# Fewer start loads, split work moved between VectorE and GpSimd, and another order on ScalarE in a gated cross-attention block

## The chip, the cores and the metric

One Trainium2 chip, all 8 cores, one batch element on each; the cores exchange nothing. The metric is the device time in microseconds of the slowest core, median of several executions.

## The reference, cut to what matters

Per core: `x` and `ctx` are 128 x 512, 32 heads of 128, everything float32.

```python
h   = layernorm(x)                                   # no weights
xn  = rmsnorm(h) * ln_weight                         # ln_weight: 512
q, k, v = xn @ w_q.T, ctx @ w_k.T, ctx @ w_v.T       # w_*: 4096 x 512, 32 heads of 128
s   = q @ k.T + position_bias                        # per head, 128 x 128
p   = softmax(where(mask, s, -inf))
att = h + concat_heads(p @ v) @ w_out.T              # w_out: 512 x 4096
x1  = x + tanh(g_xattn) * att
out = x1 + tanh(g_ffn) * (layernorm(x1) @ (w_ffn * w_scale).T + ffn_bias)
```

## The kernel before, in words

The 32 heads are worked in 8 groups of 4. A group needs four weight units of 1 MB (128 partitions x 4 x 512): its queries Q, keys K, values V, and rows O of the output projection. `unit_order` (L34) gives the order of the stream: K0 V0 Q0 K1 Q1 V1 O0, then per group Q, K, V and the O of the group before. SyncE (SP) issues the whole stream in that order into a ring of 8 raw slots (`load_unit`, L270). A unit is issued when the unit eight places before it has been consumed: for a K when its product is done, for a V, Q or O when its low half is made. Position biases (256 KB a group) go on the same queue, and late in it, behind K7, the FFN scale and bias, spread over 128 partitions (L299, L300). ScalarE issues the start loads: `ctx`, `x`, LN weight row, identity, mask and the two gates (L573 to L578).

TensorE takes float32 as it is for K, Q0, Q1, V0, scores and attention. For the V, Q and O units of later groups it multiplies a pair instead: ScalarE rounds the weights to a high half (`round_unit`, L512, one instruction of 128 x 1024 per half unit; V1 and O0 in four of 128 x 512, `FINE`), and VectorE (`vector_lo`, L646) or GpSimd (`pool_lo`, L846) subtracts it from the raw weights, which gives the low half. `made_by_pool` (L242) says who makes which part: before, GpSimd the second half of every Q, V and O, and parts 1 and 3 of V1 and O0. Per chunk of 128 rows `products` (L333) does three matmuls (high x high, high x low, low x high), 12 a unit; it waits for the low half of that chunk.

All five engines run in an order written out by hand, and each engine is in order: a wait holds up all that stands behind it. TensorE's loop for groups 2 to 6 (L470) is

```python
project_queries(g); project_keys(g, [0, 1]); turn_queries(g); turn_probs(g - 1)
project_keys(g, [2, 3]); attend(g - 1)
project_values(g, [0, 1]); scores(g); project_values(g, [2, 3]); project_out(g - 1)
```

`turn_queries` transposes what ScalarE's `copy_queries` has copied, `scores` waits for ScalarE's `copy_keys`, `attend` for VectorE's copy of the transposed probabilities, `project_out(g - 1)` for both halves of the attention output (`attention_hi` on ScalarE, `attention_lo` on VectorE). ScalarE per group: queries, V (in groups 4 to 6: V, queries), O, keys, attention, next Q, then `exps`, which wait for VectorE's `bias_scores` (bias, mask and row maximum), then `copy_values`. VectorE per group: V, transposed probabilities, transposed queries, O, attention, next Q, `bias_scores`, `normalize_probs`. GpSimd: V, O, next Q, `mask_pos`. The start is a warm-up of 13 matmuls, K0, one matmul that spreads the LN weight row over the partitions (L449), V0, the transposes of `xn`, Q0. Group 7 and the tail (L482 on) are alike before and after.

Of the kernel before, what the change touches and what calls it, by code (L numbers as in the profile page):

```python
# [30 lines left out]
MEANS = 2  # L31

# [29 lines left out]
def build_program():  # L62
# [7 lines left out]
    mask = given("mask", [P, P], U8)  # L70
    gates_in = given("gates", [2])
    pos_bias = given("pos_bias", [G, P, HG, P])
    ln_weight = given("ln_weight", [1, D])
    stream = given("weights", [len(UNITS), P * 4 * N])
    ffn_scale = given("ffn_scale", [1])
    ffn_bias = given("ffn_bias", [D])
    identity = given("identity", [P, P])
    out = nc.dram_tensor("out", [P, D], F32, kind="ExternalOutput").ap()

    with ExitStack() as stack:  # L80
# [58 lines left out]
        ln_row = sb("ln_row", [1, D])  # L139
        ones_row = sb("ones_row", [1, P])  # L140
        bias_row = sb("bias_row", [P, D])
        ident = sb("ident", [P, P])
        mask_u8 = sb("mask_u8", [P, P], U8)
        mask_add = sb("mask_add", [P, P])
        gates = sb("gates_sb", [P, 2])
        tanhs = sb("tanhs", [P, 2])
        scale_col = sb("scale_col", [P, 1])
# [13 lines left out]
        ln_landed = sem("ln_landed")  # L161
        ln_spread = sem("ln_spread")
        ident_landed = sem("ident_landed")
        mask_landed = sem("mask_landed")
        gates_landed = sem("gates_landed")
        scale_landed = sem("scale_landed")
# [102 lines left out]
        def _(sp):  # L269
# [38 lines left out]
        def _(pe):  # L308
# [57 lines left out]
            def turn(bank, tiles, turned):  # L366
                for n, tile in enumerate(tiles):
                    last = nc.tensor.transpose(bank[:, n * P:(n + 1) * P], tile, ident[:, :])  # L368
# [10 lines left out]
            def turn_probs(g, pairs=range(2)):  # L379
                for pair in pairs:  # L380
                    pe.wait_ge(probs_ready, g + 1 + (pair if g == LAST else 0))
                    if g >= 1:
                        pe.wait_ge(attn_ready, 2 * g - 1 + pair)
                    turn(attn_banks[pair], [probs[:, 2 * pair + n, 0:P] for n in range(2)], p_turned)
# [67 lines left out]
            pe.wait_ge(ident_landed, 16)  # L452
# [15 lines left out]
            project_out(0)  # L468

# [41 lines left out]
        def _(act):  # L511
# [63 lines left out]
            act.dma_start(ln_row[:, :], ln_weight).then_inc(ln_landed, 16)  # L575
            act.dma_start(ident[:, :], identity).then_inc(ident_landed, 16)
            act.dma_start(mask_u8[:, :], mask).then_inc(mask_landed, 16)
            act.dma_start(gates[:, :], gates_in.partition_broadcast(P)).then_inc(gates_landed, 16)  # L578
# [10 lines left out]
            act.wait_ge(gates_landed, 16)  # L589
            nc.scalar.activation(tanhs[:, :], gates[:, :], ACT.Tanh).then_inc(tanh_ready, 1)  # L590
            copy_values(0)
            for g in range(1, G):
                if g == 1:
                    exps(0)
                    copy_keys(1)
                if g == LAST:
                    for c in range(HG):
                        center_last(c)
                if g in (2, 3, LAST):
                    copy_queries(g)  # L600
                round_unit(("V", g))
                if g not in (1, 2, 3, LAST):
                    copy_queries(g)
                if 1 < g < LAST:
                    round_unit(("O", g - 1))
                if g == LAST - 1:
                    mean_last(0)
                    mean_last(1)
                if g > 1:
                    copy_keys(g)  # L610
                attention_hi(g - 1)
                if g == 1:
                    round_unit(("O", 0))
                if g == LAST - 1:
                    mean_last(2)
                    mean_last(3)
                if g < LAST:
                    round_unit(("Q", g + 1))
                    exps(g)
                    copy_values(g)  # L620
# [16 lines left out]
        def _(dve):  # L637
# [87 lines left out]
            def inverse_std(at):  # L725
# [23 lines left out]
            dve.wait_ge(ln_spread, 1)  # L749
            nc.vector.scalar_tensor_tensor(out=xn[:, :], in0=h[:, :], scalar=rstd[:, 1:2], in1=q_bank[:, :],  # L750
                                           op0=ALU.mult, op1=ALU.mult).then_inc(xn_ready, 1)
            dve.wait_ge(mask_landed, 16)
            nc.vector.tensor_scalar(mask_add[:, :], mask_u8[:, :], -MASKED, MASKED,
                                    ALU.mult, ALU.add).then_inc(mask_ready, 1)
            dve.wait_ge(x_turned, 1)
            nc.vector.tensor_copy(xT_f32[:, :, :], heads(turn_bank)).then_inc(xT_copied, 1)
# [6 lines left out]
            vector_lo(("V", 1), 0)  # L763
            copy_queries(1)
            vector_lo(("V", 1), 2)
# [163 lines left out]
```

## Time and profile before

| what | value |
|---|---|
| median of 3 executions | 145.13 us (144.14 to 146.01) |
| the profiled execution's own time | 145.71 us |
| its span on the slowest core (core 4) | 144.2 us |
| spans of the 8 cores | 140.8 to 144.2 us |
| busy share on core 4: TensorE, VectorE, ScalarE, GpSimd | 93%, 60%, 58%, 51% |
| weights and biases streamed | 37.23 MB on SyncE's queue, 0.61 MB on ScalarE's |

The time is that of the slowest core, so a stretch counts as far as it is on that core, and a gain on another counts only until core 4 is overtaken. The share of busy time hides that the stages differ: the ramp until about 44 us, the groups of 14.65 us after it, and a tail of some 26 us behind the first keys of group 7. Microseconds in the rows are from the span's start, unless the view says otherwise.

### The profile page before, as it was taken

To read this page: it belongs to the slowest core of one execution; us is meant where nothing else is said; L and a number is where in the kernel's file an instruction comes from. 1 tells how busy PE (TensorE), PEld (TensorE's weight loads), DVE (VectorE), ACT (ScalarE), POOL (GpSimd) and SP (SyncE) were. 2 spreads that over 40 slices of the span, in tenths; PEclk is the share of its full clock that TensorE was granted. 3 is DMA by queue.
4 is the path that set the end of the run, shared out by engine and by line. 5 is a ranking of instruction groups with operands and counts; after the bars stand their busy time and mean duration, and the time that the engine had idled before them with its cause. 6 is when DMAs were issued, how large, how long until landed. Compare 5 with 4: busy or idle time off the path is not lost.

```text
span 144.2 us, 2831 instructions; the slowest of 8 cores (140.8 to 144.2 us)
## 1 busy us (share of the span) xinstructions
PE 133.4 (93%) x823; PEld 112.2 (78%) x823; DVE 86.5 (60%) x139; ACT 83.7 (58%) x174; POOL 72.9 (51%) x38
## 2 busy tenths in 40 slices
PE   4893999999979999999999999999999999989691
PEld 1373569997649988998889888988899889868680
DVE  1055031356863994299556749594556669995683
ACT  0412070193928964587486757585899497797310
POOL 0000031125892899079927899939371670148400
PEclk9999689999999999999999999999999999999999
DMA  1997999999999999999999999999999996100002
GB/s 61 237 292 194 309 344 348 317 317 347 339 317 280 363 315 373 311 310 341 331 327 315 351 355 344 335 339 339 334 314 201 270 306 250 48 0 0 0 2 73
DMA packets 9809, 38.02 MB, mean 264 GB/s; under 512 B 1473, under 2 KB 1857, under 8 KB 7106
## 3 DMA queue, kind: packets, MB, share of 16 engines
q1 hardware_dynamic: 9072, 37.23, 80.1%
q10 hardware_dynamic: 722, 0.61, 1.8%
q8 instruction: 7, 0.11, 0.3%
q14 instruction: 8, 0.07, 0.2%
HBM read 37.57 MB, written 0.26 MB: 262 GB/s over the span
## 4 chain that ended last, share of the span: by engine, by line
PE 60%; SPq 15%; DMA 9%; DVE 5%; POOL 4%; issue 4%; DVEq 1%; ACT 1%; ACTq 0%; POOLq 0%
PE k_bank L314 15%; SPq L283 14%; DMA raw<-weights 9%; PE attn_bank L403 4%; POOL w_lo L849 4%; PE out_bank L337 4%; PE out_bank L340 4%; PE out_bank L339 4%; PE q_bank L337 4%; PE q_bank L339 4%; PE score_bank L393 4%; PE q_bank L340 4%; PE v_bank L340 3%; PE v_bank L339 3%; PE v_bank L337 3%
## 5 line engine op out<-in xcount | busy, mean ns | idle before, releaser
L849 POOL TENSOR_TENSOR w_lo<-raw,w_hi 128x1024 fp32r<-128x1024 f32 (+1 forms) x23 | 58.8, 2573 | 38.3 <-ACT w_hi L518 38.2
L518 ACT ACTIVATE w_hi<-raw 128x1024 fp32r<-128x1024 f32 (+1 forms) x46 | 42.6, 976 | 3.5 <-DMA raw<-weights 3.3
L649 DVE TENSOR_TENSOR w_lo<-raw,w_hi 128x1024 fp32r<-128x1024 f32 (+1 forms) x23 | 35.9, 1565 | 8.5 <-ACT w_hi L518 8.1
L314 PEld LDWEIGHTS k_bank<-ctx_f,raw 128*128 128x128 f32 x256 | 30.4, 192 | 2.4 <-issue 1.8
L314 PE MATMUL k_bank<-ctx_f,raw 128*128 128x128 f32 x256 | 31.5, 276 | 0.6 <-DMA ctx_f<-ctx_T 0.6
L543 ACT ACTIVATE probs<-masked_scores,neg_max 128x129 f32<-128x129 f32 x32 | 12.5, 393 | 22.9 <-DVE neg_max L673 22.9
L855 POOL TENSOR_TENSOR masked_pos<-pos,mask_add 128x512 f32<-128x512 f32 x8 | 10.3, 1290 | 22.7 <-DMA pos<-pos_bias 22.7
L337 PE MATMUL v_bank<-w_hi,ctxT_hi 128*128 128x512 f32 x28 | 12.2, 436 | 0.0
L337 PE MATMUL out_bank<-w_hi,attnT_hi 128*128 128x512 f32 x28 | 11.5, 411 | 0.2
L340 PE MATMUL v_bank<-w_hi,ctxT_lo 128*128 128x512 f32 x28 | 11.1, 397 | 0.0
L340 PE MATMUL out_bank<-w_hi,attnT_lo 128*128 128x512 f32 x28 | 11.1, 396 | 0.0
L339 PE MATMUL out_bank<-w_lo,attnT_hi 128*128 128x512 f32 x28 | 11.1, 395 | 0.0
L339 PE MATMUL v_bank<-w_lo,ctxT_hi 128*128 128x512 f32 x28 | 11.1, 395 | 0.0
L337 PE MATMUL q_bank<-w_hi,xT_hi 128*128 128x512 f32 x24 | 9.6, 402 | 0.7 <-POOL w_lo L849 0.6
L339 PE MATMUL q_bank<-w_lo,xT_hi 128*128 128x512 f32 x24 | 9.6, 398 | 0.0
L688 DVE COPY pT<-attn_bank 128x256 f32<-128x256 f32 x16 | 6.0, 417 | 5.9 <-PE attn_bank L368 5.9
L678 DVE RECIPROCAL recips<-sums 128x4 f32<-128x4 f32 (+1 forms) x9 | 1.6, 173 | 13.3 <-ACT probs L543 13.3
L340 PE MATMUL q_bank<-w_hi,xT_lo 128*128 128x512 f32 x24 | 9.5, 396 | 0.0
L403 PE MATMUL attn_bank<-pT,v_sb 128*128 128x128 f32 x64 | 8.5, 276 | 0.0
L393 PEld LDWEIGHTS score_bank<-kT,qT 128*128 128x128 f32 x60 | 7.7, 192 | 0.8 <-issue 0.4
L393 PE MATMUL score_bank<-kT,qT 128*128 128x128 f32 x60 | 8.1, 276 | 0.2 <-issue 0.2
L403 PEld LDWEIGHTS attn_bank<-pT,v_sb 128*128 128x128 f32 x64 | 7.9, 192 | 0.4 <-issue 0.4
(120 smaller groups left out, 200.0 us busy)
## 6 DMA issues: line engine op xcount, KB each, us to landing
raw<-weights SPq DMA_DIRECT2D x21, 1024.0 KB, 21.5
raw<-weights SPq DMA_DIRECT2D x18, 512.0 KB, 15.4
raw<-weights SPq DMA_DIRECT2D x12, 256.0 KB, 13.3
pos<-pos_bias SPq DMA_DIRECT2D x8, 256.0 KB, 18.3
ctx_f<-ctx_T ACTq DMA_DIRECT2D x1, 256.0 KB, 5.7
x_sb<-x ACTq DMA_DIRECT2D x1, 256.0 KB, 7.4
bias_row<-ffn_bias SPq DMA_DIRECT2D x1, 256.0 KB, 21.3
out<-h SPq DMA_DIRECT2D x2, 128.0 KB, 1.7
```

What stands on the lines that cost most here:

```text
L283: sp.dma_start(raw[:, slot, at, :].rearrange("p c n -> p (c n)"), rows[n]).then_inc(landed[slot][n], 16)
L314: end = nc.tensor.matmul(bank[:, n * P:(n + 1) * P], raw[:, INDEX[unit] % RAW_SLOTS, n, c * P:(c + 1) * P], tokens[:, c, :], start=c == 0, ...
L337: nc.tensor.matmul(bank[:, :], rows[0][:, c, :], w_hi[:, slot, c, :], start=first and c == 0, stop=False)
L339: nc.tensor.matmul(bank[:, :], rows[0][:, c, :], w_lo[:, slot, c, :], start=False, stop=False)
L340: end = nc.tensor.matmul(bank[:, :], rows[1][:, c, :], w_hi[:, slot, c, :], start=False, stop=last and c == C - 1)
L393: last = nc.tensor.matmul(bank[:, n * P:(n + 1) * P], qT[:, n, :], kT[:, n, :], start=True, stop=True)
L403: last = nc.tensor.matmul(attn_banks[pair][:, n * P:(n + 1) * P], v_sb[:, g % 2, 2 * pair + n, :], pT[:, 2 * pair + n, :], start=True, sto ...
L518: nc.scalar.activation(hi, landed_f32, ACT.Copy).then_inc(hi_pieces, 1)
L543: last = nc.scalar.activation(probs[:, n, :], masked_scores[:, n, :], ACT.Exp, bias=neg_max[:, n:n + 1], accum_out=sums[:, n:n + 1])
L649: nc.vector.tensor_tensor(lo, landed_f32, hi.bitcast(F32), ALU.subtract).then_inc(lo_vector, 1)
L849: nc.gpsimd.tensor_tensor(lo, landed_f32, hi.bitcast(F32), ALU.subtract).then_inc(lo_pool, 1)
L855: nc.gpsimd.tensor_tensor(masked_pos[:, g % 2], pos[:, g % 2], mask_add[:, :].unsqueeze(1).to_broadcast([P, HG, P]), ALU.add).then_inc(pos ...
```

## The change

- **Start loads.** Identity, mask (bytes seen as floats), LN weight by column, gates and FFN scale come as one array `table` of 128 x 168 floats on ScalarE's queue; the FFN bias as one row of 512 floats behind it. The five separate loads and the two late ones on SyncE's queue go.
- **LN weight.** The matmul that spread the row (L449) goes; the weight is multiplied in, per partition, where the transposed `xn` is copied out of PSUM.
- **FFN bias.** One matmul of the ones row with the bias row, behind `project_out(0)`, puts it into an attention bank; ScalarE copies it out times tanh of the gate, in place of GpSimd's multiply; `turn_probs(1)` waits for that copy before its second pair.
- **Low halves.** VectorE alone makes those of V1, O0, Q2 and of O1, O2, O3 (the O worked in groups 2 to 4); GpSimd keeps the second half of V2 on, of Q3 on, and of O4 on as before, and does the third `mask_pos` early.
- **ScalarE's order.** In groups 2 to 4: queries, V, keys, attention, then O, then next Q. Groups 5 to 7 as before. In group 1 the parts of O0 stand around the attention halves.
- **VectorE's order.** In groups 2 to 4 the attention's low half ahead of O; in group 1 V1's and O0's parts in the order in which TensorE takes them.

```diff
         def made_by_pool(unit, n):
-            if unit in FINE:
-                return n % 2 == 1
-            if unit == ("V", LAST):
+            kind, g = unit
+            if kind == "F":
+                return True
+            if unit in (("V", 1), ("O", 0), ("Q", 2), ("V", LAST)):
                 return False
-            return n == (0 if unit == ("O", LAST - 1) else 1) or unit == F
+            if unit == ("O", LAST - 1):
+                return n == 0
+            if g - (kind == "Q") + (kind == "O") > LATE:      # LATE = 4
+                return n == 1
+            return n in {"V": (1,), "O": (), "Q": (1,)}[kind]
...
 # SyncE
-                if unit == ("K", LAST):
-                    sp.dma_start(scale_col[:, :], ffn_scale.partition_broadcast(P)).then_inc(scale_landed, 16)
-                    sp.dma_start(bias_row[:, :], ffn_bias.partition_broadcast(P)).then_inc(bias_landed, 16)
...
 # TensorE
-            project_keys(0, [0, 1])
-            pe.wait_ge(ones_set, 2)
-            pe.wait_ge(ln_landed, 16)
-            nc.tensor.matmul(q_bank[:, :], ones_row[:, :], ln_row[:, :], start=True, stop=True).then_inc(ln_spread, 1)
-            project_keys(0, [2, 3])
+            project_keys(0)
...
             project_out(0)
+            pe.wait_ge(bias_landed, 16)
+            pe.wait_ge(ones_set, 2)
+            nc.tensor.matmul(attn_banks[1][:, :], ones_row[:, :], bias_in[:, :], start=True, stop=True).then_inc(
+                bias_spread, 1)
...
 # ScalarE, group 1 and groups 2 to 6
+            exps(0)
+            copy_keys(1)
+            round_unit(("V", 1))
+            round_unit(("O", 0), [0])
+            attention_hi(0)
+            round_unit(("O", 0), [1, 2, 3])
+            round_unit(("Q", 2))
+            exps(1)
+            copy_values(1)
+            act.wait_ge(bias_spread, 1)
+            act.wait_ge(tanh_ready, 1)
+            nc.scalar.activation(bias_row[:, :], attn_banks[1][:, :], ACT.Identity,
+                                 scale=tanhs[:, 1:2]).then_inc(gated_bias_ready, 1)
+            for g in range(2, LAST):
+                if g <= LATE:
+                    copy_queries(g)
+                    round_unit(("V", g))
+                    copy_keys(g)
+                    attention_hi(g - 1)
+                    round_unit(("O", g - 1))
+                else:
+                    round_unit(("V", g))
+                    copy_queries(g)
...
+                round_unit(("Q", g + 1))
+                exps(g)
+                copy_values(g)
...
 # VectorE
-            nc.vector.scalar_tensor_tensor(out=xn[:, :], in0=h[:, :], scalar=rstd[:, 1:2], in1=q_bank[:, :],
-                                           op0=ALU.mult, op1=ALU.mult).then_inc(xn_ready, 1)
+            nc.vector.tensor_scalar(xn[:, :], h[:, :], rstd[:, 1:2], None, ALU.mult).then_inc(xn_ready, 1)
...
-            nc.vector.tensor_copy(xT_f32[:, :, :], heads(turn_bank)).then_inc(xT_copied, 1)
+            nc.vector.tensor_tensor(xT_f32[:, :, :], heads(turn_bank), ln_cols.unsqueeze(2).to_broadcast([P, C, P]),
+                                    ALU.mult).then_inc(xT_copied, 1)
...
             vector_lo(("V", 1), 0)
+            vector_lo(("V", 1), 1)
             copy_queries(1)
+            copy_turned_probs(0)
             vector_lo(("V", 1), 2)
+            vector_lo(("V", 1), 3)
+            vector_lo(("O", 0), 0)
+            attention_lo(0)
+            vector_lo(("O", 0), 1)
+            vector_lo(("O", 0), 2)
+            vector_lo(("O", 0), 3)
+            bias_scores(1)
+            vector_lo(("Q", 2), 0)
+            vector_lo(("Q", 2), 1)
+            normalize_probs(1)
+            for g in range(2, LAST):
+                if g <= LATE:
+                    vector_lo(("V", g), 0)
+                    copy_turned_probs(g - 1)
+                    copy_turned_queries(g)
+                    attention_lo(g - 1)
+                    vector_lo(("O", g - 1), 0)
+                    vector_lo(("O", g - 1), 1)
+                    vector_lo(("Q", g + 1), 0)
+                    bias_scores(g)
+                    normalize_probs(g)
...
 # GpSimd
-            for unit in FINE:
-                pool_lo(unit, 1)
-                pool_lo(unit, 3)
+            mask_pos(2)
...
-            pool.wait_ge(bias_landed, 16)
-            pool.wait_ge(tanh_ready, 1)
-            nc.gpsimd.tensor_tensor(bias_row[:, :], bias_row[:, :], tanhs[:, 1:2].to_broadcast([P, D]),
-                                    ALU.mult).then_inc(gated_bias_ready, 1)
```

## Rows read from the trace of the kernel before

**Rows 1.** Spans of cores with the mean granted clock (1 is 2.4 GHz).

```profile
core 1: 142.8 us, clock 1.000
core 4: 144.2 us, clock 0.988
```

**Rows 2.** Timeline of core 4, TensorE: start, us, instruction, count, idle before.

```profile
44.57 0.60 PE L314 MATMUL k_bank<-ctx_f,raw 128*128 128x128 f32 x4
...
73.88 1.95 PE L314 MATMUL k_bank<-ctx_f,raw 128*128 128x128 f32 x16
...
88.87 1.95 PE L314 MATMUL k_bank<-ctx_f,raw 128*128 128x128 f32 x16
```

**Rows 3.** Timeline of core 4, TensorE in the ramp.

```profile
9.15 1.12 PE L449 MATMUL q_bank<-ln_row,ones_row 1*128 1x512 f32 x2
...
14.47 2.80 PE L328 MATMUL v_bank<-raw,ctx_f 128*128 128x512 f32 x4 [2.22 <-DMA raw<-weights]
...
28.14 3.74 PE L314 MATMUL q_bank<-xT_f,raw 128*128 128x128 f32 x32
...
43.10 0.47 PE L337 MATMUL q_bank<-w_hi,xT_hi 128*128 128x512 f32 x1 [0.60 <-POOL w_lo L849]
```

**Rows 4.** Timeline of core 0, TensorE: V0, and the scores of group 2.

```profile
12.94 1.95 PE L328 MATMUL v_bank<-raw,ctx_f 128*128 128x512 f32 x4 [0.76 <-DMA raw<-weights]
...
49.24 1.02 PE L393 MATMUL score_bank<-kT,qT 128*128 128x128 f32 x7 [0.66 <-ACT kT L524]
```

**Rows 5.** Windows of core 4: stretch, busy by engine, clock, DMA share, GB/s.

```profile
10.00:14.00 4.00, 2.25 (x17) 1.86 (x16) 2.05 (x7) 1.00 (x3) 0.00 (x0) 1.00 0.84 198
14.00:20.00 6.00, 5.53 (x12) 2.81 (x13) 1.17 (x3) 0.96 (x2) 0.00 (x0) 0.72 0.98 316
20.00:32.00 12.00, 12.00 (x108) 11.89 (x107) 4.08 (x7) 5.43 (x16) 3.02 (x3) 1.00 1.01 330
...
109.00:117.00 8.00, 8.00 (x41) 6.60 (x40) 4.49 (x8) 5.98 (x18) 3.77 (x2) 1.00 1.00 245
```

**Rows 6.** The same window of core 2, and core 4's DMA packets in it.

```profile
10.00:14.00 4.00, 4.00 (x22) 2.67 (x22) 2.25 (x9) 1.00 (x3) 0.00 (x0) 1.00 0.99 348
...
DMA packets 388, 0.79 MB, mean 198 GB/s; under 512 B 193, under 2 KB 194, under 8 KB 388
```

**Rows 7.** VectorE by form on core 4: count | busy, mean ns | idle before.

```profile
L649 DVE TENSOR_TENSOR w_lo<-raw,w_hi 128x1024 fp32r<-128x1024 f32 x19 | 32.5, 1713 | 8.0 <-ACT w_hi L518 7.7
L688 DVE COPY pT<-attn_bank 128x256 f32<-128x256 f32 x16 | 6.0, 417 | 5.9 <-PE attn_bank L368 5.9
...
L696 DVE TENSOR_TENSOR attnT_lo<-attn_bank,attnT_hi 128x256 fp32r<-128x256 f32 x14 | 5.3, 414 | 1.6 <-ACT attnT_hi L553 1.6
...
L670 DVE TENSOR_TENSOR masked_scores<-score_bank,masked_pos 128x512 f32<-128x512 f32 x7 | 4.8, 680 | 2.0 <-PE score_bank L393 2.0
```

**Rows 8.** The low halves on VectorE, ns min/median/max; the page's group of ScalarE's rounding.

```profile
L649 DVE TENSOR_TENSOR w_lo<-raw,w_hi x23: 693/1226/2847, 31.0 to 128.8; 128x1024 fp32r<-128x1024 f32 x19, 128x512 fp32r<-128x512 f32 x4
...
L518 ACT ACTIVATE w_hi<-raw 128x1024 fp32r<-128x1024 f32 (+1 forms) x46 | 42.6, 976 | 3.5 <-DMA raw<-weights 3.3
```

**Rows 9.** Timelines of core 4, VectorE and GpSimd.

```profile
30.24 0.69 DVE L679 TENSOR_TENSOR probs<-probs,recips 128x512 f32<-128x512 f32 x1
...
48.88 2.13 DVE L649 TENSOR_TENSOR w_lo<-raw,w_hi 128x1024 fp32r<-128x1024 f32 x1
...
96.35 1.21 DVE L649 TENSOR_TENSOR w_lo<-raw,w_hi 128x1024 fp32r<-128x1024 f32 x1
...
47.46 9.15 POOL L849 TENSOR_TENSOR w_lo<-raw,w_hi 128x1024 fp32r<-128x1024 f32 x3 [3.26 <-ACT w_hi L518]
...
96.88 2.94 POOL L849 TENSOR_TENSOR w_lo<-raw,w_hi 128x1024 fp32r<-128x1024 f32 x1 [2.20 <-ACT w_hi L518]
```

**Rows 10.** Core 1, ScalarE's exps of group 4 and TensorE's turn in group 5.

```profile
84.47 0.40 ACT L543 ACTIVATE probs<-masked_scores,neg_max 128x129 f32<-128x129 f32 x1 [5.16 <-DVE neg_max L673]
...
89.23 0.63 PE L368 MATMUL turn_bank<-ident,q_sb 128*128 128x128 f32 x4 [1.20 <-ACT q_sb L530]
```

More of the change, by code:

```diff
@@ L31 @@
 MEANS = 2
+LATE = 4
+TABLE = P + P // 4 + C + 4
 def unit_order():
@@ L69, in build_program @@
     ctx_T = given("ctx_T", [P, C, P])
-    mask = given("mask", [P, P], U8)
-    gates_in = given("gates", [2])
     pos_bias = given("pos_bias", [G, P, HG, P])
-    ln_weight = given("ln_weight", [1, D])
     stream = given("weights", [len(UNITS), P * 4 * N])
-    ffn_scale = given("ffn_scale", [1])
-    ffn_bias = given("ffn_bias", [D])
-    identity = given("identity", [P, P])
+    ffn_bias = given("ffn_bias", [1, D])
+    table_in = given("identity_mask_ln_gates_scale", [P, TABLE])
     out = nc.dram_tensor("out", [P, D], F32, kind="ExternalOutput").ap()
@@ L574, in _ @@
             act.dma_start(x_sb[:, :], x_rows).then_inc(x_landed, 16)
[L575 to L578, printed above, removed]
+            act.dma_start(table[:, :], table_in).then_inc(table_landed, 16)
+            act.dma_start(bias_in[:, :], ffn_bias).then_inc(bias_landed, 16)
             act.wait_ge(ones_set, 1)
@@ L588, in _ @@
             nc.scalar.activation(xT[0][:, :, :], xT_f32[:, :, :], ACT.Copy).then_inc(xT_hi_ready, 1)
-            act.wait_ge(gates_landed, 16)
-            nc.scalar.activation(tanhs[:, :], gates[:, :], ACT.Tanh).then_inc(tanh_ready, 1)
+            act.wait_ge(table_landed, 16)
+            nc.scalar.activation(tanhs[:, :], gates, ACT.Tanh).then_inc(tanh_ready, 1)
             copy_values(0)
[L592 to L599, printed above, removed]
-                    copy_queries(g)
-                round_unit(("V", g))
-                if g not in (1, 2, 3, LAST):
+            exps(0)
@@ L609, in _ @@
-                if g > 1:
+                    if g == LAST - 1:
+                        mean_last(0)
+                        mean_last(1)
                     copy_keys(g)
[L611 to L620, printed above, removed]
+                    attention_hi(g - 1)
@@ L621, in _ @@
+                    if g == LAST - 1:
+                        mean_last(2)
+                        mean_last(3)
+                round_unit(("Q", g + 1))
+                exps(g)
+                copy_values(g)
+            for c in range(HG):
+                center_last(c)
+            copy_queries(LAST)
+            round_unit(("V", LAST))
+            copy_keys(LAST)
+            attention_hi(LAST - 1)
             round_unit(("O", LAST - 1), [0])
@@ L844, in chained, with pool_lo @@
                 pool.wait_ge(pool_chain, links[0])
-            def pool_lo(unit, half=1):
+            def pool_lo(unit, half):
                 landed_f32, hi, lo = split_tiles(unit, half)
@@ L861, in _ @@
             mask_pos(1)
-            for unit in FINE:
-                pool_lo(unit, 1)
-                pool_lo(unit, 3)
-            for g in range(1, LAST):
-                if g > 1:
-                    pool_lo(("V", g))
-                if g > 1:
-                    pool_lo(("O", g - 1))
-                pool_lo(("Q", g + 1))
+            mask_pos(2)
+            for g in range(2, LAST):
+                if g <= LATE:
+                    pool_lo(("V", g), 1)
+                    pool_lo(("Q", g + 1), 1)
+                else:
+                    pool_lo(("V", g), 1)
+                    pool_lo(("O", g - 1), 1)
+                    pool_lo(("Q", g + 1), 1)
                 mask_pos(g + 1)
```

68 lines of the change are left out of this document (29 added, 39 removed).

## The prediction

> **What bounds the kernel now.** The spans of the cores come first, since the slowest sets the time: core 4 takes 144.2 us, core 1 142.8 [rows 1]. The profiled execution took 145.71 us, so 1.5 us lie around core 4's span; it is 0.58 us above the median of the runs, 145.13. The chain of waits of core 4 is TensorE's own work nearly without a break from the keys of group 2 on, so I read TensorE's timeline next. Keys of group 2 start at 44.57, of group 4 at 73.88, of group 5 at 88.87 [rows 2]: two groups of 14.65 us, then one of 14.99. There TensorE is the bound, and a faster helper gives nothing but those 0.34 us. The tail is not changed. What can move is the ramp, up to 44.57.
>
> The ramp has two parts. Until Q1 ends, at 28.14 + 3.74 = 31.88, TensorE waits for loads: 2.22 us for V0 on core 4, 0.76 us on core 0 [rows 3, 4]. Core 4 then runs at a mean granted clock of 0.72, below the full 2.4 GHz, and takes 2.80 us for four V0 matmuls for which core 0 takes 1.95 [rows 3 to 5]; that is most of what sets core 4 apart. After 31.88 it waits for low halves: 0.60 us for GpSimd's half of Q2, the last of several such waits [rows 3]. The work there is that of a later group without keys and query transposes: 14.65 - 3.74 - 0.5 (estimate from four of the small matmuls' kind) = 10.4 us. It took 44.57 - 31.88 = 12.7. So 2.3 us are waits.
>
> **The change, part by part.**
>
> *Low halves of group 1.* VectorE's order from the end of the probabilities (30.24 + 0.69 = 30.93 [rows 9]): four parts of V1 at 0.69 [rows 8], the queries' copy at 0.68 (taken as the 128 x 512 addition from PSUM), two copies of probabilities at 0.42, four parts of O0 at 0.69, two attention halves at 0.41, bias addition and maximum at 0.68 each (the second an estimate of like size), two halves of Q2 at 1.21 [rows 7 to 9]. That is 11.7 us, done at 42.6. Neighbours overlap: 16 copies by 417 ns are 6.7 us, but busy 6.0, 0.08 a pair [rows 7]; over 14 joints about 1 us, so 41.6. I take 41.8, nearer to the overlapped end, as every instruction here has its input by then. TensorE needs 1.47 us from the last low half of Q2 to the keys (43.10 to 44.57 [rows 2, 3]) and 0.15 for the release (estimate): keys at 43.4, ends 43.2 and 44.2.
>
> TensorE's own side ends at the same place: 31.88 + 10.4, plus the new bias matmul, for which the LN matmul's 1.12 us stand [rows 3], is 43.4. The matmul costs nothing as long as VectorE is the later one; with faster low halves it would be the bound, 1.1 us. So the gain is 44.57 - 43.4 = 1.15 us, ends 0.4 and 1.35. What makes the low halves cheap is GpSimd's idleness: a VectorE half takes 1.21 us alone and 2.13 beside GpSimd's run of three [rows 9].
>
> *LN matmul and start loads.* The removed 1.12 us stand ahead of the wait for V0 on both cores, so the wait grows by as much and nothing is gained: V0 comes when its load comes. Does it come earlier? Between 10 and 14 us core 4 moves 198 GB/s against 330 later, and 193 of its 388 packets are under 512 B, mask and gates among them [rows 5, 6]. If they were the cause, the window's shortfall is worth 4 x (1 - 198/330) = 1.6 us. But core 2 moves 348 GB/s in the same window with the same loads [rows 6]. I take 0; ends 0.3 later (the wider array) and 1.6 earlier. The multiply by the LN weight takes the place of a copy of the same size, 0.69. Issues on ScalarE's queue go from six to four, and two late ones on SyncE's go; SyncE's waits on low halves of V1, O0 and Q2 end earlier, none later.
>
> The Trainium skill ("DMA: Bandwidth & Descriptors", Specifications) puts line rate at 512 B and more, with read-modify-write below; by that rule the 1.6 us come back, but core 2's row speaks against its deciding here.
>
> *Late bias load.* Rates are down to 245 GB/s from 109 to 117 us, but TensorE is busy for all 8.00 of them [rows 5]: no gain.
>
> *Bias on ScalarE.* `turn_probs(1)` waits for it, and keys, attention and all of group 2 stand behind. With scores biased by about 39.4, four exps and two copies (some 2.8 us) end near 42.3; TensorE arrives two us after 43.4. Behind it on ScalarE stands the copy of Q2's queries, free only at 43.4. Cost 0, margin 1 us.
>
> *ScalarE's order, groups 2 to 4.* Queries ahead of V in group 4 removes its 0.34 us, since V4 no longer holds up the query transposes. Keys ahead of O removes core 0's wait of 0.66 us for the keys' copy in group 2 [rows 4]; core 4 has none, so it does not enter the sum. GpSimd loses three O halves, VectorE gains three: 1.2 us each under TensorE's O and V.
>
> *Group 5, the price.* O and Q are now rounded behind attention, so group 4's exps come later, and group 5 still rounds V ahead of the query copy. On core 1 that stretch shows its price: exps at 84.47, transposes at 89.23, 4.76 us, with TensorE idle for 1.20 [rows 10]. In the new order attention ends some 5.5 us into group 4 (keys 3.7, transposes 0.9, attention 0.9, estimates); attention copy 0.5, three roundings at 0.98 [rows 8], a low half of Q5 at 1.21, bias and maximum 1.4, joints 0.4: exps at 11.9 into the group, transposes possible at 16.65. TensorE gets there 1.8 us (half the keys) into the next group, at 16.45. Cost 0.2; ends 0 and 1.8, the upper if Q5's half takes the longest 2.85 [rows 8].
>
> **Sum.** -1.15 - 0.34 + 0.2 = -1.3 on core 4: 145.7 - 1.3 = 144.4 for the profiled execution. Core 1 and its like fall by at least as much, so core 4 stays slowest. On the median's scale, 0.58 lower, that is 143.8; where no core has core 4's start, waits like core 0's 0.66 count as well. I predict 143.6, with 142.5 to 144.7 as this case's own range.
>
> **Rivals.**
> - *The start recovers* (26%). The small packets did starve core 4; V0 comes 1 to 1.6 us earlier, the clock holds, and cores like 1 are the slowest: 142.8 - 1.15 - some 0.6 + 1.5 = 142.5, and 141.7 if they too get 0.8 earlier. For it: core 4's row; against: core 2's. I put 142.0.
> - *Given back* (17%). Group 5's wait is 1.8, not 0.2, or the longer silence ahead of V0 takes the clock from more cores, at core 4's price: 143.8 + 1.4 = 145.2, within 2%.
> - *VectorE becomes the bound in groups 2 to 4* (8%), the side of slower. ScalarE has O's first half ready 7.0 us into a group; O, O and Q must be split before TensorE takes Q at 11.8. It decides where the three average over 1.6 us; the mean of all was 1.71 [rows 7]. At 2.13 [rows 9] the last is done at 13.4, 1.6 late, thrice: 143.8 + 4.8 = 148.6. Against: GpSimd has no O half in these groups, its V half is early, and where VectorE starts first it keeps 1.21 while GpSimd takes 2.94 [rows 9].
>
> The Trainium skill ("SBUF — State Buffer", SBUF: two separate sides) states an exclusive lock of the port that VectorE and GpSimd share, the second blocking until the first is done. By that rule the half at 48.88 waits for GpSimd's first third, to 50.5, and takes 2.8; the row has 2.13, so the trace agrees on the blocking and not on all of it. At 2.8 the last rival would come to some 154.
>
> **How the numbers follow.** The likeliest case has 49%. Below 141.6 lies a quarter of the first rival, above 145.7 a quarter of *given back* and all of the last, 19% together: range 141.6 to 145.7. Two per cent, about what a measurement of this kernel can tell, is 142.2 and 148.0. Faster: three quarters of the first rival and a tenth of the likeliest, 24%. Slower: half of the last, 4%. Within: 72%.
>
> **What would show it.** Keys of group 2 start 11.5 us after Q1's end, not 12.7, with VectorE without idle time from 31 to 42 and its halves at 1.2; group 4 at 14.65; a wait of ScalarE's query copy at the transposes of group 5; V0 still late on one core or another. Wrong: halves of 2 us in groups 2 to 4, a wait on them at Q3 to Q5, or GB/s above 300 from 10 to 14 us on all cores.

## The result, and the profile after

The changed kernel takes 142.62 us (median of 4, 142.26 to 142.93) beside 145.38 us for the kernel before on the same chip: ratio 0.9864, interval 0.9818 to 0.9909. It is faster by 1.4%, less than the 2% that were called a difference. 143.6 was predicted, with 141.6 to 145.7 as the range and 142.5 to 144.7 as the likeliest case's own. The profiled execution took 142.59 us; its slowest core, core 7, spans 141.1 us, so again 1.5 us lie around the span. 144.4 had been worked out for it.

Spans and granted clocks of the cores after the change (core 4 had 144.2 us and 0.988 before [rows 1]):

```profile
core 0: 140.1 us, clock 0.995
...
core 4: 139.7 us, clock 0.999
core 5: 139.5 us, clock 0.999
...
core 7: 141.1 us, clock 0.997
```

No core's mean clock lay below 0.995 in any of the four executions, and the cores lie within 1.6 us of each other; before it was 3.4 us. The prediction's sum had core 4 stay the slowest; it is now among the early ones.

Windows of core 7 after (stretch, busy by engine, clock, DMA share, GB/s), against [rows 5]:

```profile
10.00:14.00 4.00, 2.78 (x18) 2.35 (x19) 1.78 (x7) 1.00 (x3) 0.00 (x0) 1.00 1.00 339
14.00:20.00 6.00, 6.00 (x37) 4.34 (x36) 1.39 (x2) 2.60 (x4) 1.06 (x1) 1.00 0.99 325
...
109.00:117.00 8.00, 7.94 (x44) 6.59 (x42) 5.76 (x9) 6.08 (x17) 3.75 (x2) 1.00 0.98 316
```

From 10 to 14 us core 7 moves 339 GB/s with the DMA engines always busy; over all cores it is 303 to 339, where cores 3 and 4 had 198. Late in the run it is 316 for 245, at no gain, as TensorE is busy throughout.

TensorE of core 7 after: V0, Q1, the bias matmul, Q2, and the keys of groups 2 to 6, to be read with [rows 2, 3]:

```profile
13.24 1.95 PE L326 MATMUL v_bank<-raw,ctx_f 128*128 128x512 f32 x4 [0.68 <-DMA raw<-weights]
...
25.23 3.74 PE L312 MATMUL q_bank<-xT_f,raw 128*128 128x128 f32 x32
...
36.95 1.12 PE L467 MATMUL attn_bank<-bias_in,ones_row 1*128 1x512 f32 x2
38.00 0.50 PE L335 MATMUL q_bank<-w_hi,xT_hi 128*128 128x512 f32 x1
...
40.91 1.95 PE L312 MATMUL k_bank<-ctx_f,raw 128*128 128x128 f32 x16
...
60.33 1.13 PE L403 MATMUL attn_bank<-pT,v_sb 128*128 128x128 f32 x8 [0.17 <-DVE pT L698]
70.61 1.95 PE L312 MATMUL k_bank<-ctx_f,raw 128*128 128x128 f32 x16
85.25 1.95 PE L312 MATMUL k_bank<-ctx_f,raw 128*128 128x128 f32 x16
87.44 0.63 PE L366 MATMUL turn_bank<-ident_table,q_sb 128*128 128x128 f32 x4 [0.24 <-ACT q_sb L530]
```

V0 still waits for its load, for 0.68 us instead of 2.22. From V0 to the keys of group 2 the timeline lists no idle time. Q1 ends at 28.97, the keys of group 2 (K2) start 11.94 us later; before it was 12.77 on this core and 12.69 on core 4. Over all cores it went from 12.7 to 13.0 down to 11.7 to 12.1. Keys of group 4 to keys of group 5 is 14.64. Group 5 takes 15.06 to 15.08 on the eight cores, 0.43 over 14.65, and the wait named there is the one for ScalarE's query copy. Group 3 is longer on five cores, by 0.14 to 0.55 us. Here it is 0.41, and the attention waits for VectorE's copy of the turned probabilities, which stands behind V3's low half.

VectorE and GpSimd of core 7 after, with [rows 7 to 9]:

```profile
33.35 1.89 DVE L659 TENSOR_TENSOR w_lo<-raw,w_hi 128x512 fp32r<-128x512 f32 x3
...
36.55 2.35 DVE L659 TENSOR_TENSOR w_lo<-raw,w_hi 128x1024 fp32r<-128x1024 f32 x2
...
62.99 3.50 DVE L659 TENSOR_TENSOR w_lo<-raw,w_hi 128x1024 fp32r<-128x1024 f32 x3 [0.52 <-ACT w_hi L518]
...
65.87 2.88 POOL L875 TENSOR_TENSOR w_lo<-raw,w_hi 128x1024 fp32r<-128x1024 f32 x1 [3.80 <-ACT w_hi L518]
```

Three halves in 3.50 us in group 3: 1.17 each. GpSimd starts its half of Q at 65.87, when VectorE is in the last of the three. So VectorE did not become the bound.

Waits that core 4 did not have are gone as well. Core 6 of the kernel before, TensorE's waits from 40 to 60 us (in total, times, longest):

```profile
PE score_bank L393 <- ACT kT L524: 1.2, 1, 1.2
```

Cores 1, 6 and 7 of the kernel before needed 101.3 to 101.7 us from K2 to the end, the other five 99.6 to 100.3; after the change all eight need 99.7 to 100.4.

### The profile page after: what moved, and what is told of

It reads as the page before. It is cut to its first block, busy times and chain, and to the rows that moved or that the text cites. A ratio compares the mean times of both kernels' runs of the same rounds, so it can differ in the third digit from the quotient of the medians.

```text
span 141.1 us, 2827 instructions; the slowest of 8 cores (139.5 to 141.1 us)
## 1 busy us (share of the span) xinstructions
PE 132.2 (94%) x823; PEld 112.1 (80%) x823; DVE 86.0 (61%) x147; ACT 85.0 (60%) x175; POOL 52.7 (37%) x29
## 4 chain that ended last, share of the span: by engine, by line
PE 47%; SPq 23%; DMA 15%; DVE 5%; issue 5%; ACT 1%; DVEq 1%; ACTq 0%
SPq L284 21%; DMA raw<-weights 15%; PE k_bank L312 10%; PE attn_bank L403 4%; PE out_bank L335 3%; PE out_bank L338 3%; PE out_bank L337 3%; PE score_bank L393 3%; PE q_bank L337 3%; PE v_bank L338 3%; PE v_bank L337 3%; PE q_bank L335 3%; PE v_bank L335 3%; PE q_bank L338 3%; PE attn_bank L366 2%
## 5 line engine op out<-in xcount | busy, mean ns | idle before, releaser
L875 POOL TENSOR_TENSOR w_lo<-raw,w_hi 128x1024 fp32r<-128x1024 f32 x15 | 40.0, 2675 | 40.7 <-ACT w_hi L518 40.6
L659 DVE TENSOR_TENSOR w_lo<-raw,w_hi 128x1024 fp32r<-128x1024 f32 (+1 forms) x31 | 36.3, 1203 | 11.7 <-ACT w_hi L518 11.7
L543 ACT ACTIVATE probs<-masked_scores,neg_max 128x129 f32<-128x129 f32 x32 | 12.5, 393 | 18.1 <-DVE neg_max L683 18.1
L335 PE MATMUL v_bank<-w_hi,ctxT_hi 128*128 128x512 f32 x28 | 12.1, 433 | 0.0
L524 ACT ACTIVATE kT<-k_bank 128x512 f32<-128x512 f32 x8 | 4.8, 594 | 8.2 <-PE k_bank L312 8.0
```

The source lines that it names most:

```text
L335: nc.tensor.matmul(bank[:, :], rows[0][:, c, :], w_hi[:, slot, c, :], start=first and c == 0, stop=False)
L543: last = nc.scalar.activation(probs[:, n, :], masked_scores[:, n, :], ACT.Exp, bias=neg_max[:, n:n + 1], accum_out=sums[:, n:n + 1])
L659: nc.vector.tensor_tensor(lo, landed_f32, hi.bitcast(F32), ALU.subtract).then_inc(lo_vector, 1)
L875: nc.gpsimd.tensor_tensor(lo, landed_f32, hi.bitcast(F32), ALU.subtract).then_inc(lo_pool, 1)
```

## Experiments

The medians of the kernel before on the chips used were 144.6 to 146.2 us, so kernels are compared by their ratio to it; 0.01 is 1.45 us. The difference of two ratios is itself uncertain by some 0.9 us. "Apart" and "again" are against the changed kernel, unless said otherwise.

### What held up the start

**Mask and gates apart.**

```diff
-TABLE = P + P // 4 + C + 4
+TABLE = P + C + 4
 act.dma_start(table[:, :], table_in).then_inc(table_landed, 16)
+act.dma_start(mask_u8, mask).then_inc(mask_landed, 16)
+act.dma_start(gates, gates_in.partition_broadcast(P)).then_inc(gates_landed, 16)
```

> The changed kernel with the mask (128 rows of 128 bytes) and the gates (128 rows of 8 bytes) as two loads of their own again; identity, LN weight and scale stay in one array. Theory A, the small rows starve the start: the stretch from 10 to 14 us falls below 300 GB/s on some cores (198 before, 303 to 339 after the change), V0 starts 1 to 1.6 us later on those cores, one of them can lose its clock as core 4 did, and the time is 0.8 to 1.5 us above that of the changed kernel, 143.4 to 144.1. Theory B, the start varies from run to run or it is another load (the LN row) that matters: above 300 GB/s on all cores, V0 as early as after the change (11.6 to 13.2), time 142.6.

0.9963 (0.9926 to 1.0): of the 2.0 us gained 1.4 are lost. Cores 2 and 5 are at clock 0.988. Windows of core 2:

```profile
10.00:12.00 2.00, 1.13 (x8) 0.97 (x8) 1.25 (x5) 0.51 (x2) 0.00 (x0) 1.00 0.38 130
...
14.00:20.00 6.00, 6.00 (x17) 3.15 (x18) 1.39 (x2) 1.94 (x3) 0.14 (x1) 0.72 1.01 334
```

The DMA engines are busy for 0.38 of two microseconds and the clock is at 0.72 after that: core 4's picture [rows 5]. On cores 2 and 5 V0 starts at 13.88 and 14.86. Six cores of the same execution moved over 300 GB/s with the same loads. Theory A holds.

**The gates alone, the mask alone.** Each is one of the two added lines above, the other array staying in the table.

> The changed kernel with the gates alone (128 packets of 8 bytes) as a load of their own; mask, identity, LN weight and scale stay in one array. With mask and gates both apart V0's first half landed at 13.0 us on the mean of the cores and at 14.7 on the worst (12.1 and 13.1 after the change), Q0's second half at 18.3 (16.8), and the time was some 1.4 us longer; the 8-byte packets lay scattered from 8.5 to 15.6 us, among V0's. Theory A, the 8-byte packets do it: V0 and Q0 as late as that, one core or another loses its clock, time 144.0 to 144.8. Theory B, the mask's 128 packets of 128 bytes do it: V0 at 12.1, time 142.6. Theory C, both by their number: half of it, 143.3.

> The changed kernel with the mask alone (128 packets of 128 bytes) as a load of its own; the gates stay in the array. Theory A, the 8-byte packets of the gates do it: V0's first half lands at 12.1 us on the mean as after the change, time 142.6. Theory B, the mask's packets do it: V0 at 13.0, time 144.0 to 144.8. Theory C, both by their number: 143.3.

Gates apart 0.9940 (0.9896 to 0.9984), mask apart 0.9882 (0.9825 to 0.9939): 1.1 us lost by the gates, 0.3 by the mask, and the second lies inside the intervals. So does the difference of the two, 0.8 us. V0's first half landed at 12.11 us on the mean of the cores after the change, at 12.84 with the mask apart and at 13.06 with the gates apart; on the worst core at 13.1, 13.6 and 14.6. The mean does not part the two loads; the worst core, which sets the time, points at the gates.

Core 3 with the gates apart, its packets from 10 to 14 us and those of ScalarE's queue among them (q10: packets, MB, share of the engines' time):

```profile
DMA packets 376, 1.01 MB, mean 253 GB/s; under 512 B 121, under 2 KB 121, under 8 KB 376
...
q10 hardware_dynamic: 87, 0.00, 1.2%
```

And TensorE's timeline there, at V0:

```profile
14.71 1.96 PE L328 MATMUL v_bank<-raw,ctx_f 128*128 128x512 f32 x4 [2.21 <-DMA raw<-weights]
```

The 87 packets of ScalarE's queue take 1.2% of the engines' time, and yet 253 GB/s is what is left: their cost does not stand in their own time but in engines that sit idle beside them (0.38 busy in the windows above). The other sign is the clock. In 13 of 16 executions of the changed kernel with the gates apart (this one, and the one with the mask apart too) some core's mean clock was 0.990 or less. With the gates in the table it was 7 of 52, over nine kernels; the last two kernels below are left out, as a wait late in them lowers the clock by itself. In the kernel before, where the gates are apart too, it was only 15 of 62. There the LN matmul's 1.12 us fill part of the wait for V0; whether that is the reason was not tried.

The Trainium skill ("DMA: Bandwidth & Descriptors", Specifications) sets 512 B as the least for line rate. Both loads lie below that, and both delayed V0's landing, so the sign agrees. That the packets of 8 B cost more time than those of 128 B is likely by the worst core and the clock, and not shown clear of the intervals.

**The kernel before, packed.** Identity, mask and gates in one array; LN row, its matmul and the late loads stay.

```diff
-act.dma_start(ident[:, :], identity).then_inc(ident_landed, 16)
-act.dma_start(mask_u8[:, :], mask).then_inc(mask_landed, 16)
-act.dma_start(gates[:, :], gates_in.partition_broadcast(P)).then_inc(gates_landed, 16)
+act.dma_start(table[:, :], table_in).then_inc(table_landed, 16)
```

> The kernel before with one thing of the change: identity, mask and gates come in one array and one load; the LN row with its matmul, the late loads of bias and scale and everything else stay. Theory A, the small rows starve the start: from 10 to 14 us all cores move over 300 GB/s, V0 starts before 13.3 on all, no core loses its clock, and the time falls from 145.1 by what core 4 lost against core 1, some 1.4 us, to 143.7. Theory B, they do not matter: 198 GB/s and a late V0 on one core or another, time 145.1.

0.9930 (0.9901 to 0.9960): 1.0 us of 1.4 expected, half of the whole gain from this alone. Core 7 moved 280 GB/s, the others 307 to 344; V0 started at 13.7 and 14.0 on two cores. Theory A holds in its direction and not in every core: the start still varies. The slowest core of that execution, core 6, lost its clock elsewhere: V1's load came late, TensorE waited 1.70 us for GpSimd's low half of V1, and the clock was 0.83 from 30 to 40 us.

**The LN matmul again.**

```diff
-project_keys(0)
+project_keys(0, [0, 1])
+pe.wait_ge(ln_landed, 16)
+nc.tensor.matmul(q_bank[:, :], ones_row[:, :], ln_row[:, :], start=True, stop=True)
+project_keys(0, [2, 3])
```

> The changed kernel with the LN row loaded and its matmul (1.12 us) between the two halves of K0 again, its result used by nobody. The prediction said that this matmul stands ahead of the wait for V0 and costs nothing. After the change TensorE waits 0.94 us for K0's second half and 0.68 us for V0 on core 7, and up to 1.36 us for V0 on other cores, so 1.12 us still fit into the two waits: time 142.6, V0 as early as after. Rival, the wait left is too short, or the extra load pushes V0's back: V0 0.3 to 1.1 us later and 142.9 to 143.7.

0.9843 (0.9792 to 0.9895), not different from the changed kernel. TensorE of core 5, where V0 was late in any case:

```profile
9.46 1.12 PE L452 MATMUL q_bank<-ln_row,ones_row 1*128 1x512 f32 x2
10.51 2.05 PE L315 MATMUL k_bank<-ctx_f,raw 128*128 128x128 f32 x16
13.60 1.96 PE L329 MATMUL v_bank<-raw,ctx_f 128*128 128x512 f32 x4 [1.04 <-DMA raw<-weights]
```

1.04 us of wait are left behind the matmul: with the gates in the table it costs nothing, as predicted.

### What sets the keys of group 2

**The old split of group 1.** GpSimd makes parts 1 and 3 of V1 and O0 and the second half of Q2; VectorE's order in group 1 is that of before again.

```diff
-if unit in (("V", 1), ("O", 0), ("Q", 2), ("V", LAST)):
-    return False
+if unit in FINE:
+    return n % 2 == 1
+if unit == ("V", LAST):
+    return False
```

> The changed kernel with the split of group 1 as before: GpSimd makes parts 1 and 3 of V1 and O0 and the second half of Q2, VectorE the others. Theory of the prediction: the low halves set the start of the keys of group 2, Q1's end to K2 is 12.7 us again in place of 11.95, and VectorE's halves beside GpSimd's take 2 us and more; with the bias matmul now in the same place, time 0.7 to 1.2 us above the changed kernel, 143.3 to 143.8. Rival, group 1 is set by TensorE's own work and the start alone moved the time: Q1's end to K2 stays at 12.0 and the time at 142.6.

0.9924 (0.9886 to 0.9962): 0.9 us lost, just at the edge of what can be told. VectorE and GpSimd of core 4:

```profile
32.35 4.62 DVE L661 TENSOR_TENSOR w_lo<-raw,w_hi 128x512 fp32r<-128x512 f32 x3
...
32.57 3.33 POOL L872 TENSOR_TENSOR w_lo<-raw,w_hi 128x512 fp32r<-128x512 f32 x2 [1.61 <-ACT w_hi L520]
```

Three quarter units take VectorE 4.62 us beside GpSimd and 1.89 alone. Q1's end to K2 is 12.5 us on six cores and 12.9 on two, for 11.7 to 12.1 after the change; by this step the rival falls. The time holds more than the step: core 5, the slowest of that execution, also waited 2.37 us for V0 and lost its clock there, with the gates in the table.

**The bias matmul in the last group**, in two halves there, scaled by a row times the gate; ScalarE's copy of the bias goes.

```diff
-nc.tensor.matmul(attn_banks[1][:, :], ones_row[:, :], bias_in[:, :], start=True, stop=True)
+nc.tensor.matmul(turn_bank[:, columns], gated_row[:, :], bias_in[:, columns], start=True, stop=True)
```

> The changed kernel with the bias matmul (1.12 us, ahead of the queries of group 2) taken out of group 1: it is done in two halves in the last group, where TensorE waits 0.49 us for probabilities and 0.88 us for y, with a row scaled by the gate, and the last addition reads it from PSUM; ScalarE's bias copy goes too. It tells what sets the start of K2. From Q1's end to K2 it is 11.7 to 12.1 us after the change, TensorE without a gap. Theory A, VectorE is the later one, as predicted: its first half of Q2 is done at 37.75 on core 7 and the matmul ends at 38.0, so only 0.2 us are gained: K2 11.5 after Q1, time 142.4. Theory B, TensorE alone sets it: 10.7 after Q1, time 141.6. Rival, the halves cost in the last group what they save: 142.6 to 143.0.

0.9891 (0.9826 to 0.9956): no gain in time. The step is there, as theory A has it: 11.44 to 11.48 on five cores (11.56 to 12.71 on the other three), and the wait that it uncovers is VectorE's. Core 5:

```profile
25.06 3.74 PE L312 MATMUL q_bank<-xT_f,raw 128*128 128x128 f32 x32
...
37.38 0.47 PE L335 MATMUL q_bank<-w_hi,xT_hi 128*128 128x512 f32 x1 [0.76 <-DVE w_lo L659]
40.25 1.95 PE L312 MATMUL k_bank<-ctx_f,raw 128*128 128x128 f32 x16
```

So VectorE alone allows 11.46 and TensorE with the matmul 11.72: a tie within 0.3 us.

### The orders of groups 2 to 6

**O ahead of keys and attention on ScalarE, groups 2 to 4.**

```diff
 round_unit(("V", g))
+round_unit(("O", g - 1))
 copy_keys(g)
 attention_hi(g - 1)
-round_unit(("O", g - 1))
```

> The changed kernel with ScalarE's order of groups 2 to 4 partly as before: queries, V, then O, then keys and attention; VectorE's and GpSimd's shares stay as changed. The prediction: keys ahead of O is what removes the wait for the keys' copy ahead of the scores of group 2 (0.66 us on core 0 before; it stood on five of the eight cores), and O behind the attention is what makes the wait of group 5. Theory A, as predicted: a wait of 0.3 to 0.7 us at the scores in groups 2 to 4 comes back on most cores, while the 0.43 us at the query transposes of group 5 stay (that order is not touched): time 142.9 to 143.3. Theory B, the order is worth nothing, and the scores' wait went since the loads come earlier: no wait at the scores, time 142.6.

1.0143 (1.0095 to 1.0190): 4.0 us lost, some ten times what was expected, and slower than the kernel before. Waits of TensorE on core 5 from 36 us on (in total, times, longest):

```profile
PE q_bank L335 <- DVE w_lo L659: 1.8, 3, 1.2
PE turn_bank L366 <- ACT q_sb L530: 1.3, 1, 1.3
...
PE score_bank L393 <- ACT kT L524: 0.9, 1, 0.9
```

VectorE and GpSimd of that core in group 2:

```profile
50.65 5.69 DVE L659 TENSOR_TENSOR w_lo<-raw,w_hi 128x1024 fp32r<-128x1024 f32 x3
...
52.22 3.03 POOL L875 TENSOR_TENSOR w_lo<-raw,w_hi 128x1024 fp32r<-128x1024 f32 x1 [3.71 <-ACT w_hi L518]
```

The expected wait at the scores is there (0.9, and 1.9 on core 0): the keys' copy stands behind O1's rounding, which waits for O1's load. Two more come with it. VectorE's low halves of O follow the attention, so they start late and fall together with GpSimd's half of Q: 1.90 us each in place of 1.17, and Q3 waits 1.2. And group 5 waits 1.3, not 0.43. Group 2 takes 15.0 to 18.2, groups 3 and 4 take 15.2 (16.1 once), group 5 takes 16.2. Theory A had one place right and a tenth of the price. The kernel before had VectorE's O ahead of the attention as well, so this mix is neither of the two kernels, and the 4.0 us are not what the order is worth against the kernel before.

**O's second half on GpSimd again, groups 2 to 4.**

```diff
-return n in {"V": (1,), "O": (), "Q": (1,)}[kind]
+return n == 1
```

> The changed kernel with the second half of O in groups 2 to 4 made by GpSimd again (VectorE makes the first), orders as changed. The prediction costs this move at nothing, as TensorE's O and V lie over it. Theory A: groups 2 to 4 keep 14.65 us, no wait of TensorE for a low half, time 142.6; VectorE's halves beside GpSimd's rise from 1.2 to some 2 us, hidden. Theory B, the move was needed: GpSimd's O half (2.4 us or more after its V half) or VectorE's Q half beside it is late for O's second half or for Q, a wait of 0.3 to 1 us in each of the groups 2 to 4, time 143.5 to 145.

0.9971 (0.9936 to 1.0006): 1.55 us lost, theory B. Core 5:

```profile
64.87 5.85 POOL L874 TENSOR_TENSOR w_lo<-raw,w_hi 128x1024 fp32r<-128x1024 f32 x2 [2.61 <-ACT w_hi L518]
...
70.86 0.48 PE L335 MATMUL q_bank<-w_hi,xT_hi 128*128 128x512 f32 x1 [0.30 <-POOL w_lo L874]
```

O's half and Q's half follow each other on GpSimd, and Q's is late: 15.48 us per group for 14.65, and 15.31 in group 5. By these rows the loss is 2.7 us on nearly every core. The ratio's base may be why it shows less: on the chip of this run, of O ahead of the keys and of all together the kernel before took 146.2 us, about 1 us more than elsewhere, and the changed kernel was not run there.

**Queries first in groups 5 and 6.**

```diff
-round_unit(("V", g))
 copy_queries(g)
+round_unit(("V", g))
```

> The changed kernel with one order of ScalarE changed: in groups 5 and 6 it copies the queries ahead of rounding V, as in groups 2 to 4. Theory: the wait of 0.43 us at the query transposes of group 5, found on all cores, is the roundings of V5 (0.98 us each) ahead of that copy; it goes, group 5 takes 14.65 in place of 15.08, and the time is 142.6 - 0.43 = 142.2. Rival: the exps of group 4 are late themselves, the probabilities' transposes wait next, right behind the query transposes, and nothing is gained: 142.6; or V5's low half is now late at its product and 0.5 us are lost: 143.1.

0.9879 (0.9817 to 0.9941): nothing gained. Group 5 takes 14.65 on every core, as the theory has it; then group 6 takes 15.1 (scores behind a copy of keys that stands behind two means), and the transposes of group 7 wait longer, here on core 7:

```profile
PE turn_bank L366 <- ACT q_sb L530: 0.8, 1, 0.8
```

The rival had the right outcome and named the wrong wait.

**Queries first in group 5 alone, with room made in group 7.**

```diff
-for c in range(HG):
-    center_last(c)
+center_last(0)
+center_last(1)
 copy_queries(LAST)
 round_unit(("V", LAST))
+center_last(2)
 ...
 copy_values(LAST)
+center_last(3)
 ...
 copy_turned_probs(LAST)
+split_last(2)
+split_last(3)
 attention_lo(LAST)
```

> The changed kernel with the wait of group 5 taken out and no new one let in: in group 5 alone ScalarE copies the queries ahead of rounding V (group 6 keeps its order); in group 7 the third centring of the last output weights goes behind the roundings of V and the fourth behind the values' copy, and VectorE's third and fourth parts of them behind the last copy of turned probabilities. Theory: with the queries first in both groups the 0.43 us of group 5 came back as 0.46 at the scores of group 6 (a copy of keys behind the means) and 0.78 at the query transposes of group 7 (a copy of queries behind four centrings, 2.55 us); here neither stands ahead of those copies for longer than after the change, so groups 5 and 6 take 14.65 each, the transposes of group 7 wait for nothing, the tail from K7 on keeps 26.1, and the time is 0.4 to 0.5 below the changed kernel's, ratio to the kernel before 0.983. Rival: ScalarE or VectorE has no room, and a wait of 0.4 us or more comes up at group 6 or 7: 0.986 to 0.99, and the trace names the engine.

1.0148 (1.0094 to 1.0201). Groups 5 and 6 do take 14.65 (14.84 on one core) and no transpose of queries waits; the loss of 4 us stands where the VectorE parts were put. Core 3's timeline, VectorE, GpSimd and TensorE:

```profile
126.47 3.52 DVE L717 SCALAR_TENSOR_TENSOR last_lo<-raw,neg_means,last_hi 128x512 fp32r<-128x512 f32 x2
129.91 2.30 DVE L722 SCALAR_TENSOR_TENSOR last_lo<-neg_means,last_hi 128x8 fp32r<-128x8 f32 x1
...
126.84 5.34 POOL L882 TENSOR_TENSOR w_lo<-raw,w_hi 128x1024 fp32r<-128x1024 f32 x2 [3.34 <-ACT w_hi L518]
...
132.46 0.77 PE L423 MATMUL score_bank<-last_hi,ctxT_hi 128*128 128x256 f32 x2 [3.90 <-DVE last_lo L722]
```

And its window behind that wait (clock, DMA share and GB/s are the last three):

```profile
132.00:136.00 4.00, 3.54 (x18) 3.48 (x18) 2.66 (x8) 0.00 (x0) 0.18 (x1) 0.58 0.00 0
```

GpSimd makes the halves of the last weights just then. An instruction of 128 x 8, 0.16 us after the change, takes 2.30 and ends with GpSimd's second half, at 132.2. TensorE is silent for 3.90 us, and all eight cores then show a granted clock of 1.2 GHz for a while (0.50 from 132 to 136 us on cores 1, 4 and 7; means of the whole span 0.974 to 0.988).

The Trainium skill ("SBUF — State Buffer", SBUF: two separate sides) says of the port that VectorE and GpSimd share that, with a VectorE instruction of two SBUF inputs against a GpSimd one that reads SBUF, whichever starts first gets it for the whole instruction and "the other fully blocks". These rows agree: the two ends lie 0.03 us apart.

**All of it together**, with VectorE's Q2 halves around the bias addition, its turned probabilities ahead of V's low half, and the means and centrings set apart in another way:

```diff
-bias_scores(1)
 vector_lo(("Q", 2), 0)
+add_bias(1)
 vector_lo(("Q", 2), 1)
+find_max(1)
 ...
-vector_lo(("V", g), 0)
 copy_turned_probs(g - 1)
+vector_lo(("V", g), 0)
```

> The changed kernel with what the runs so far point to. (1) The bias matmul goes to the waits of the last group as in the run with the late bias matmul. (2) In group 1 VectorE makes the first half of Q2 ahead of the bias addition and the second ahead of the maximum. (3) In groups 2 to 4 it copies the turned probabilities ahead of V's low half. (4) In groups 5 and 6 the queries are copied ahead of V; to pay for it, three of ScalarE's four means in group 6 and O's second half go behind the keys' and attention's copies, and three of its four centrings of the last output weights in group 7 behind the roundings of V (VectorE's parts of them likewise). Theory: copying the queries first alone moved the wait of 0.43 us from group 5 to the scores of group 6 (0.46) and the query transposes of group 7 (0.78), which now have room; (4) gives 0.43, (3) up to 0.4 on some cores, (1) and (2) 0.3 to 1.0 unless V1's loads are late: time 141.2 to 142.0. Rival: ScalarE has no time left in groups 6 and 7, the waits only move on, and the start's loads set K2: 142.6 to 143.2.

1.0166 (1.0106 to 1.0226), against theory and rival alike. Q1's end to K2 does fall to 10.47 on core 7. But group 2 then takes 15.8 there, and keys of group 3 start at 55.6 with or without it. Core 5's ScalarE, GpSimd and TensorE at that place:

```profile
50.43 1.06 ACT L522 ACTIVATE w_hi<-raw 128x1024 fp32r<-128x1024 f32 x1 [0.90 <-DMA raw<-weights]
...
51.64 2.40 POOL L895 TENSOR_TENSOR w_lo<-raw,w_hi 128x1024 fp32r<-128x1024 f32 x1 [4.07 <-ACT w_hi L522]
...
54.18 0.47 PE L335 MATMUL q_bank<-w_hi,xT_hi 128*128 128x512 f32 x1 [0.61 <-POOL w_lo L895]
```

Q3's load, its rounding and GpSimd's half make a chain, and a faster group 1 runs into it. The rest of the loss is waits for V4's low half (1.0) and for the last probabilities (2.1). How much each of its edits costs was not tried one by one. None of the runs was faster than the changed kernel by more than the intervals.

## Why the prediction was right or wrong

- **The bound, and where it can move:** half right. TensorE's groups of 14.65 us are as before, and on core 4 the ramp gave all of the gain: K2 at 39.95 for 44.57 us. But the sum was made on core 4 alone. Cores 1, 6 and 7 had K2 at 40.7 to 41.4 before; the ramp gave core 1 only 0.6 us. The stretch behind K2 became 2.0 us shorter there; most of that were waits for the query and key copies (1.2 and 0.5), which core 4 did not have.
- **Low halves of group 1, -1.15:** right in mechanism, the term a little too large. Core by core Q1's end to K2 fell by 0.8 to 1.3 us, on core 4 by 0.97, and undoing the split costs 0.9 us. VectorE's end came as worked out (Q2's second half at 38.9, 10.9 after the probabilities). TensorE's own side was the later one, not VectorE: 11.72 against 11.46, so "the matmul costs nothing" is off by 0.3.
- **Start loads, 0:** this is the step that failed. Packing them was worth 1.0 us in the kernel before, and taking them apart again costs 1.4. [Rows 5] had the sign, with 1.6 as its price. The argument against it was core 2's 348 GB/s with the same loads [rows 6]. But the same packets hit some cores of an execution and spare others, and the time is that of the slowest: one spared core clears nothing. The prediction's own sign of being wrong, over 300 GB/s from 10 to 14 us on all cores, came (303 to 339). So the mechanism of the rival *the start recovers* came, on top of the likeliest case's; 142.62 lies between its 142.0 and the forecast. That 142.62 also lies within the likeliest case's own 142.5 to 144.7 is luck, as that case had V0 late and core 4 slowest. The prediction laid the sign on all packets under 512 B; the runs point at the 8-byte gates above all, without parting them from the mask for certain.
- **LN matmul, late bias load, bias on ScalarE, 0 each:** the first is shown by its run, with the gates in the table. For the other two the trace shows no wait: TensorE was busy from 109 to 117 us before, and `turn_probs(1)` waits for nothing.
- **Group 4, -0.34:** held, 14.64.
- **Keys ahead of O, not in the sum, and O halves to VectorE, 0:** as terms of before against after they may stand, but they were taken for small, and are not. They are what lets the ramp's gain through: without the first the kernel loses 4.0 us, without the second 1.55 or more. The row that showed it, core 0's 0.66 [rows 4], was left out as core 4 had none. Core 4 had none since it reached group 2 late; a core that is early meets O1's load there.
- **Group 5, +0.2:** right in place and sign; 0.43. No order tried here had it back: with the queries first ScalarE's means and centrings of groups 6 and 7 are late next, and with those moved VectorE's parts of the last weights are.
- **The rival on VectorE:** it did not come in the changed kernel (1.17 a half, under its point of 1.6), but it did with O ahead of the keys: 1.90, and a wait at Q. The point was placed well, and the changed order keeps the kernel off it: GpSimd starts its half of Q when VectorE has 0.6 us of its three left.

What stays open: why the small packets leave DMA engines idle on some cores and not on others; whether the gates cost time by their 8 bytes or because all 128 packets read the same 8 bytes; whether the mask's packets cost time; and how the 2.0 us divide between start, split and orders, as each was undone by itself and the parts need not add up.

## What to carry to other kernels

When one core of several shows a slow stretch, price it in full, and do not let a neighbour with the same instructions clear it: the slowest core sets the time and the draw is new in each execution. Pack broadcast scalars into a load that goes by whole rows. An edit that looks worth nothing by itself can be the condition under which another one's gain survives; ask of each stage made earlier which load it now reaches first, and read the rows of the cores that were already early.

## What the runs showed of the hardware

- A load of 128 packets of 8 bytes cost the changed kernel some 1.1 us (0.2 to 2.0), through idle engines and a late V0, though 87 packets of its queue took only 1.2% of the DMA engines' recorded time in 4 us of one core. A load of 128 packets of 128 bytes delayed V0's landing by 0.73 us on the mean of the cores (those of 8 bytes by 0.95) and had no cost in time clear of the intervals.
- A VectorE instruction of 128 x 8 took 2.30 us in place of 0.16 beside a GpSimd subtraction, and three of 128 x 512 took 4.62 in place of 1.89.
- 3.90 us of silence on TensorE late in the kernel took its clock from 2.4 to 1.2 GHz on all eight cores; waits of 2.2 to 2.4 us for V0 did so on four cores, where four V0 matmuls then took 2.40 to 3.52 us instead of 1.95, and waits of 2.2 to 2.5 us on three other cores did not (2.21 on core 3 and 2.51 on core 2 with the gates apart).
